# Four-layer graph network on one core: order of the weights' transfers, clearing of the record buffer, unit bases and first product

**Profiler page.** How to read it: one execution, slowest core, us unless ns; L and a number is a source line. 1 busy time by engine, 2 the same in 40 slices (tenths; PEclk the granted TensorE clock), 3 DMA queues, 4 the chain that set the end, 5 groups by cost and what they waited for, 6 DMA issues and landing times. The chain is left out here.

```text
span 1132.4 us, 23101 instructions
## 1 busy us (share of the span) xinstructions
PE 1055.1 (93%) x7185; PEld 763.3 (67%) x7217; DVE 719.7 (64%) x1710; ACT 480.1 (42%) x1210; POOL 430.4 (38%) x350
## 2 busy tenths in 40 slices
PE   4999979899999999999948999999999879999998
PEld 2444447768787887877836777777777756954883
DVE  7759879845215115125167999999999768613753
ACT  3010039833114123023046777777777426712650
POOL 5777777015082272280006645654565100000000
PEclk9999989979999999999968999999999989999999
DMA  8010000022031032020026666665665320000000
GB/s 283 10 46 9 9 10 8 1 112 75 1 111 74 0 111 74 17 94 0 1 75 164 187 170 169 175 187 154 160 157 158 59 75 1 1 1 1 1 1 37
DMA packets 66720, 84.35 MB, mean 74 GB/s; under 512 B 37937, under 2 KB 41073, under 8 KB 66418
## 3 DMA queue, kind: packets, MB, share of 16 engines
q0 software_dynamic: 15616, 39.34, 12.9%
q1 hardware_dynamic: 51058, 44.43, 12.8%
HBM read 78.29 MB, written 5.44 MB: 74 GB/s over the span
## 5 line engine op out<-in xcount | busy, mean ns | idle before, releaser
L1071 POOL DMA_INDIRECT shared<-xup_dram,rb x144 | 139.8, 971 | 142.3 <-DMA rb<-records 66.4
L1187 PE MATMUL bank<-msg,ohy 128*64 128x128 f32 x1440 | 180.5, 277 | 0.5 <-DVE acc L1411 0.3
L1190 PE MATMUL bank<-msg,ohy 128*64 128x128 f32 x1440 | 180.6, 277 | 0.0
L1187 PEld LDWEIGHTS bank<-msg,ohy 128*64 128x64 f32 x1440 | 154.7, 137 | 37.0 <-issue 36.7
L1190 PEld LDWEIGHTS bank<-msg,ohy 128*64 128x64 f32 x1440 | 154.7, 137 | 0.0
L294 POOL DMA_INDIRECT records<-rec,pos_i x128 | 137.8, 1077 | 40.8 <-issue 39.7
L1293 ACT ACTIVATE ohy<-oh,rb 128x64 f32<-128x64 f32 x576 | 146.3, 333 | 10.6 <-DVE oh L1387 6.2
L1401 DVE TENSOR_TENSOR msg<-bank,shared 128x768 f32<-128x768 f32 x144 | 135.6, 942 | 0.0
L336 PE MATMUL bank<-ohs,ohd 128*128 128x512 bf16 x480 | 112.0, 386 | 5.2 <-DVE ohs L529 3.2
L336 PEld LDWEIGHTS bank<-ohs,ohd 128*128 128x128 bf16 x512 | 50.6, 99 | 66.7 <-DVE ohs L529 4.8
L172 POOL TENSOR_SCALAR wA_hi<-stage 128x2048 fp32r<-128x2048 f32 x7 | 13.4, 1914 | 168.6 <-PE bank L736 168.6
(11 more groups left out here) (291 smaller groups left out, 2294.7 us busy)
## 6 DMA issues: line engine op xcount, KB each, us to landing
w_sb<-in_L_gnn_W_dram SPq DMA_DIRECT2D x12, 512.0 KB
stage<-in_L_gnn_Wq_dram SPq DMA_DIRECT2D x4, 1024.0 KB, 5.1
stage<-in_L_gnn_Wk_dram SPq DMA_DIRECT2D x4, 1024.0 KB, 7.1
stage<-in_L_gnn_Wv_dram SPq DMA_DIRECT2D x4, 1024.0 KB, 5.0
stage<-in_L_gnn_Wskip_dram SPq DMA_DIRECT2D x4, 1024.0 KB, 5.1
stage<-in_L_gnn_Wlin_dram SPq DMA_DIRECT2D x4, 1024.0 KB, 5.3
shared<-xup_dram,rb POOLq DMA_INDIRECT x144, 3.7
records<-rec,pos_i POOLq DMA_INDIRECT x128
```

The costliest lines, as they stand in the source:

```text
L1071: pool.indirect_dma_start(sg[:, i, :], None, xup_dram.ap()[:, :], bass.IndirectOffsetOnAxis(ap=rb[:, b, i, R_SRC:R_SRC + 1].bitcast(I32), ...
L1187: pe.matmul(bank[0:GW, col * MUL:(col + 1) * MUL], rows[:, y, :], m[:, blk, :], start=(k == 0 and n in (0, 4)), stop=(k == FT - 1 and n >= ...
L1190: mm = pe.matmul(bank[GW:P, col * MUL:(col + 1) * MUL], rows[:, y, :], m[:, blk, :], start=(k == 0 and n == 0), stop=(k == FT - 1 and n == ...
```

**Starting point.**

- time, median of 3 runs: 1131.8 us (1130.33 to 1133.0)
- profiled execution, its own time: 1134.47 us
- its span: 1132.4 us
- granted TensorE clock, mean: 0.971 of full
- TensorE busy: 1055.1 us (93%)
- VectorE busy: 719.7 us (64%)
- ScalarE busy: 480.1 us (42%)
- GpSimd busy: 430.4 us (38%)
- granted clock, 20.5 to 28 us: 0.64
- granted clock, 226 to 232 us: 0.62
- granted clock, 232 to 237.6 us: 0.50
- granted clock, 577 to 583 us: 0.50

**Computes.**

```python
edge_index = jnp.stack([src, dst])
x = _layernorm(x + _L0_gnn_ref(x, edge_index, W, a))
x = _layernorm(x + _L1_gnn_ref(x, edge_index, Wq, bq, Wk, bk, Wv, bv, Wskip, ...))
x = _layernorm(x + _L2_gnn_ref(x, edge_attr_4, edge_attr_8, edge_index, ...))
x = _layernorm(x + _L3_gnn_ref(x, edge_index, ...))

def _L0_gnn_ref(x, edge_index, W, a):
    mask = jnp.zeros((n, n), dtype=bool).at[src, dst].set(True)
    xh = jnp.einsum('hoi,ni->hno', W, x)
    e = jnp.where(mask, s_i[:, :, None] + s_j[:, None, :], 0.0)
    att = jax.nn.softmax(leaky(e), axis=2)
    return jnp.einsum('hij,hjo->hio', att, xh)

def _L1_gnn_ref(...):          # first product of every head: q = x @ Wq + bq
    alpha = jnp.einsum('ehc,ehc->eh', q[dst], k[src]) / np.sqrt(OUT_DIM)
    ...

def _L2_gnn_ref(...):
    x0, x1 = _lin_irreps(x0, x1, W_up0, W_up1)      # the feature weights, wup
    for W in (W_mlp1, W_mlp2, W_mlp3):
        h = SILU_2MOM * silu(h @ W / sqrt(W.shape[0]))
    tpw = h @ W_mlp4 / sqrt(W_mlp4.shape[0])
    s0, s1 = x0[sender], x1[sender]                 # gathered per edge
    ...
    msg0 = jax.ops.segment_sum(m0, receiver, num_segments=num_nodes)
```

**Modification.** The transfers of `wup` go ahead of those of `wm4` and of the second pair's edge features and get a semaphore of their own, which TensorE waits for instead of all six transfers; the output weights are waited for later. `fill` is cleared by a ScalarE activation with scale 0 instead of a GpSimd memset. The three instructions for `ubase` go from ahead of the first one-hots to behind the low parts of two weight matrices. The layer-0 statistics are taken node block by node block, the first two ahead of the last two results. Layer 1's first product waits for the rows of `xT_lo` one by one. The low part of `h3` of the first pair is computed after one gather instead of three.

```diff
--- before.py
+++ after.py
@@ -269,10 +269,9 @@
                     pool.affine_select(out=tri[:, :], in_=ones[:, :], compare_op=ALU.is_gt, fill=0.0, base=0,
                                        pattern=[[1, P]], channel_multiplier=-1).then_inc(s_ident, 1)
 
-                    pool.memset(fill[:, :, :], 0.0).then_inc(s_fillset, 1)
+                    pool.memset(rec[:, :, R_DST + 1:], 0.0).then_inc(s_rec, 1)
                     pool.wait_ge(s_fillset, 1)
                     pool.memset(fill[:, :, R_DST:R_DST + 1], -1.0).then_inc(s_fillset, 1)
-                    pool.memset(rec[:, :, R_DST + 1:], 0.0).then_inc(s_rec, 1)
                     pool.wait_ge(s_idx, 32)
                     pool.tensor_copy(rec[:, :, R_SRC].bitcast(I32), src_i[:, :]).then_inc(s_rec, 1)
                     pool.wait_ge(s_att, 32)
@@ -417,6 +416,9 @@
                     act.sem_inc(s_ts, 4)
                     act.sem_inc(s_xTc, 2)
                     act.sem_inc(s_ex, 2)
+                    act.wait_ge(s_v0, 1)
+                    act.activation(fill[:, :, :], iota[:, None, 0:REC].to_broadcast([P, NU * UNIT // P, REC]), ACT.Copy,
+                                   scale=0.0).then_inc(s_fillset, 1)
                     for n in range(2 * KB):
                         act.wait_ge(s_t0, n + 1)
                         t = xT if n < KB else w0T
@@ -517,12 +519,6 @@
                     s.link(dve.tensor_reduce(pos_f[:, :], scan_g[:, :, :].rearrange("p g t -> p t g"), AX.X, ALU.add))
                     dve.tensor_copy(pos_i[:, :], pos_f[:, :]).then_inc(s_pos, 1)
 
-                    s.link(dve.tensor_tensor(ub_c[:, :, :], iota[:, 0:NF, None].to_broadcast([P, NF, NG]),
-                                             sc[:, 2, None, :].to_broadcast([P, NF, NG]), ALU.is_ge))
-                    s.link(dve.tensor_reduce(ub_f[:, :], ub_c[:, :, :], AX.X, ALU.add))
-                    s.link(dve.tensor_scalar(ubase[:, :], ub_f[:, :], float(ACC_W), -float(ACC_W), ALU.mult, ALU.add))
-
-
                     def one_hots(tile, k):
                         dve.wait_ge(s_ohfree, tile + 1)
                         dve.tensor_scalar(ohd[:, k, :], iota_h[:, :], dst_f[:, bass.ds(tile, 1)], None, ALU.is_equal)
@@ -542,6 +538,10 @@
 
                     low_weights(0)
                     low_weights(1)
+                    s.link(dve.tensor_tensor(ub_c[:, :, :], iota[:, 0:NF, None].to_broadcast([P, NF, NG]),
+                                             sc[:, 2, None, :].to_broadcast([P, NF, NG]), ALU.is_ge))
+                    s.link(dve.tensor_reduce(ub_f[:, :], ub_c[:, :, :], AX.X, ALU.add))
+                    s.link(dve.tensor_scalar(ubase[:, :], ub_f[:, :], float(ACC_W), -float(ACC_W), ALU.mult, ALU.add))
                     with dve.Fori(ET // 16 + 1, ET // 8) as i:
                         for k in range(4):
                             one_hots(i * 4 + k, k)
@@ -639,11 +639,11 @@
                     with dve.Fori(1, H0 - 1) as h:
                         head(h)
                     head(H0 - 1, last=True)
-                    for c in (2, 3):
-                        for part in range(2):
-                            result(H0 - 1, c, part)
-                    dve.wait_ge(s_y, 4 * H0 + 2)
-                    for c in range(NB):
+                    for c in range(NB):
+                        if c >= 2:
+                            for part in range(2):
+                                result(H0 - 1, c, part)
+                        dve.wait_ge(s_y, 4 * (H0 - 1) + c + 3)
                         sums(dve, s, y0[:, c, :], c)
                     layernorm(dve, s, s_ln0, s_ln0r, y0, xs, s_lnx0)
 
@@ -722,9 +722,8 @@
                             mm = pe.transpose(ps[4 + k][:, c * P:(c + 1) * P], xs[:, c, k * P:(k + 1) * P], ident[:, :])
                         mm.then_inc(s_xT0, 1)
                     pe.wait_ge(s_bT, 2)
-                    pe.wait_ge(s_free, KB)
-
-                    def product(bank, left, lcols, right, start=True, stop=True, wait_last=None):
+
+                    def product(bank, left, lcols, right, start=True, stop=True, wait_last=None, by_rows=False):
 
 
 
@@ -732,6 +731,8 @@
                         for k in range(KB):
                             if k == KB - 1 and wait_last:
                                 wait_last()
+                            if by_rows:
+                                pe.wait_ge(s_free, k + 1)
                             for n, (a, b) in enumerate(SPLIT_PASSES):
                                 mm = pe.matmul(bank, left[a][:, k, lcols], right[b][:, k, :],
                                                start=(start and k == 0 and n == 0),
@@ -750,8 +751,12 @@
                         for job, w, base in ((0, wA, GQ), (1, wB, GK)):
                             pe.wait_ge(s_split, i * 5 + job + 6)
                             for c in range(KB):
-                                bank_free(base + c)
-                                product(ps[4 + c][:, :], w, slice(c * P, (c + 1) * P), xT_s).then_inc(s_full, 1)
+                                if base == GQ and c == 0:
+                                    pe.wait_ge(s_free, i * GROUPS + 1)
+                                else:
+                                    bank_free(base + c)
+                                product(ps[4 + c][:, :], w, slice(c * P, (c + 1) * P), xT_s,
+                                        by_rows=(base == GQ and c == 0)).then_inc(s_full, 1)
                         for c in range(NB):
                             bank_free(GS + c)
                             if c == 0:
@@ -986,6 +991,7 @@
                 sem(n) for n in ("s_x2", "s_x3in", "s_wm", "s_upd", "s_lows"))
             s_ln1a, s_ln1ar, s_ln1b, s_ln1br, s_ln2, s_ln2r = (
                 sem(n) for n in ("s_ln1a", "s_ln1ar", "s_ln1b", "s_ln1br", "s_ln2", "s_ln2r"))
+            s_wup = sem("s_wup")
             s_w4, s_gate_pe, s_o2c, s_flx = (sem(n) for n in ("s_w4", "s_gate_pe", "s_o2c", "s_flx"))
             STEPS, COPIES = 4, 7
             NEXT_AT, SECOND_AT = {0: 2, 3: 3}, {4: 0, 5: 1}
@@ -1015,11 +1021,11 @@
                         rows = slice(u * HID, (u + 1) * HID)
                         sp.dma_start(wmB[rows, rows], wm2).then_inc(s_wm, 16)
                         sp.dma_start(wmC[rows, rows], wm3).then_inc(s_wm, 16)
-                    load_input(1, 1)
-                    sp.dma_start(wup[:, 0, :], wup0).then_inc(s_w2, 16)
-                    sp.dma_start(wup[:, 1, :], wup1).then_inc(s_w2, 16)
+                    sp.dma_start(wup[:, 0, :], wup0).then_inc(s_wup, 16)
+                    sp.dma_start(wup[:, 1, :], wup1).then_inc(s_wup, 16)
                     for half in range(2):
                         sp.dma_start(wm4_sb[half * HID:(half + 1) * HID, :], wm4).then_inc(s_w2, 16)
+                    load_input(1, 1)
                     for j, w in enumerate((wout0, wout1)):
                         sp.dma_start(wout[:, j, :, :], w.rearrange("(k p) v -> p k v", p=P)).then_inc(s_w2, 16)
 
@@ -1102,7 +1108,7 @@
                     pool.wait_ge(s_xup, 16 * NB)
                     for i in range(PT):
                         gather(0, 0, i)
-                        if i == 2:
+                        if i == 0:
                             low_h3(0, 0)
                     pair(0, 0, 0)
                     with pool.Fori(0, PAIRS // 2 - 1) as j:
@@ -1209,7 +1215,7 @@
                     pe.wait_ge(s_lows, 5)
                     edge_mlp(0, 0, 0, 0)
                     edge_mlp(0, 0, 0, 1)
-                    pe.wait_ge(s_w2, 16 * 6)
+                    pe.wait_ge(s_wup, 32)
                     for c in range(NB):
                         turn_features(pe, c)
                         if c:
@@ -1245,6 +1251,7 @@
                                                   acc[0:GW, j * ACC_W + 4 * MUL:(j + 1) * ACC_W], ident[0:GW, 0:GW])
                         mm.then_inc(s_mT2, 1)
                     pe.wait_ge(s_mT2a, 5)
+                    pe.wait_ge(s_w2, 16 * 4)
                     pe.wait_ge(s_mT2v, 4)
                     for c in range(NB):
                         nodes = slice(c * P, (c + 1) * P)
@@ -1367,7 +1374,7 @@
                             low_hidden(0, 1)
                         dve.wait_ge(s_up, c + 1)
                         dve.tensor_scalar(xup[:, c, :], ps[c][:, :], MUL ** -0.5, None, ALU.mult).then_inc(s_upd, 1)
-                    dve.wait_ge(s_w2, 16 * 6)
+                    dve.wait_ge(s_w2, 16 * 4)
                     c4 = SILU_2MOM * HID ** -0.5
                     s.mark(dve.tensor_scalar(wm4_sb[:, 0:3 * MUL], wm4_sb[:, 0:3 * MUL], c4, None, ALU.mult))
                     s.link(dve.tensor_scalar(wm4_sb[:, 3 * MUL:], wm4_sb[:, 3 * MUL:], c4 * 3.0 ** -0.5, None, ALU.mult))
```

**Outcome.** Run time went down by 1.3%.

The changed kernel takes 1118.3 us (median of three runs, 1117.75 to 1118.3) against 1131.8 before. The ratio is 0.9871 with a 95% interval of 0.9832 to 0.9911, which is 14.6 us at its centre. One execution of the kernel before differs from the next by up to 9 us (1126.61 to 1135.77 over 17 runs on one chip), so the moments of the trace say more about single parts than the times do.

What follows compares the result with a forecast made beforehand. TensorE, busy 93% of the span, was taken as the bound, so only idle or half-clock stretches at stage seams could be won. The terms sum to -11.5 us, half a microsecond given back: 1120.8 us, range 1117.5 to 1125.5.

Steps and rivals of the forecast that it cites:

- The clock at the start: First one-hot products of layer 0: without the 3.17 us gap ahead, up to 2 us of half clock may go; 1 counted.
- The earlier start: Start of layer 0: first one-hot product near 19.2 instead of 23.64 us, -4.4; about 2.5 from the clear moved to ScalarE.
- The unit bases: Start of layer 0: three instructions moved away leave 2.0 us more; they fit VectorE's 9.4 us idle during the projection.
- The layer norm: End of layer 0: two statistics of 0.62 us move ahead, but TensorE's bias matmuls end just before VectorE; -0.3 us.
- Layer 1's first product by rows: Second layer's start: rows remove the 1.80 us wait for the last `xT_lo`, -1.8, and 0.7 more for an earlier clock rise.
- Layer 2: Third layer: TensorE's 3.28 us wait for transfers queued ahead goes, shifting projection, store and gather; low half of `h3` worth little; -3.3.
- The half microsecond given back: Third layer: half a microsecond returned to the sum for gathers that now queue behind the low half of `h3`.
- The way it might have ended slower: Gathers land after VectorE asks and TensorE's clock halves some 15 us more in the seams: about 1135 us; slower 0.03.

Runs made afterwards that it cites:

- a second comparison: The changed kernel once more, unaltered, beside the kernel before on the same chip: 1118.78 us, ratio 0.9886 (0.9845 to 0.9927).
- four changed kernels: The changed kernel once more (1118.78 us) and three of the four with parts put back, all but the one with its start undone; each shows 4.8 us.
- four other traces: Profiles of the changed kernel once more and the three with parts other than the rows put back; first product 3.3 us after the first transpose.

**Why the prediction was wrong: right places, too small a sum.**

The prediction said 1120.8 us, 11.0 less than before, with a range from 1117.5 to 1125.5. The changed kernel took 1118.3 us, but the ratio of 0.9871, applied to the 1131.8 before, makes 1117.2, just below the range: a gain of 13.5 to 14.6 us, 12.9 in a second comparison. The direction and the places were right. The sum was short, and the step that failed is the term for TensorE's clock at the start: it was counted as one microsecond, and it is 2.9. That the time fell 0.3 us outside the range and not inside is within the spread; that the term was too small is not.

The main cause of the gain is the start of layer 0, where GpSimd's clear of the buffer `fill` had held VectorE up and the unit bases stood ahead of the first one-hot matrices. With both put back alone the changed kernel took 1125.6 us, 7.0 us more by the ratios, and all its six runs lie above all seven of the changed kernel. In the traces the projection of layer 0 comes 6.7 us earlier than before (47.4 against 54.1 us): 3.8 us of earlier start and 2.9 us of clock.

- **The clock at the start.** One microsecond was counted for it, "up to 2" allowed. It was 2.9: the same one-hot products took 27.6 us at full clock against 30.5. Fourteen products of zeros in the gap of the kernel before brought 27.7 us with nothing started earlier, so the idle time is the cause. It varies: behind the same 3.17 us gap the changed kernel with its start undone lost 1.7 us, still more than was counted. The page "TensorE: Matmul & The Clock Gate" of the Trainium skill, section "Wait — 56ns, not 53.3ns?", gives 426.7 and 215.7 ns from one 512-column product to the next at either level; the traces agree with 0.43 and 0.22 us.
- **The earlier start.** It was put at 4.4 us in all, 2.5 from the clear and 2.0 from the unit bases. The whole was right: the first one-hot product comes 3.8 us earlier in the trace of the result and up to 4.6 in three others with both parts. The split was not. Two runs that differ in the clear alone start it at 24.10 and 20.18 us, 3.9 us apart; their times are 1125.6 and 1119.91 us. VectorE's casts took 0.23 us instead of 2.47, as forecast, and 2.48 again with the clear back on GpSimd. What was overlooked is a second meeting of the two engines: GpSimd's subtraction (2.36 us) now falls on VectorE's first one-hot matrix, which takes 1.83 us instead of 0.35. The page "SBUF — State Buffer" of the Trainium skill, section "SBUF: two separate sides", says that VectorE in a two-port mode and GpSimd take an exclusive lock on one port pair and the loser waits for the whole instruction. The traces agree in their times, though they do not show the mode: the two casts of before end within 0.2 us of GpSimd's clear (5.57 us), and the slow matrix ends 0.14 us behind the subtraction (19.32 us).
- **The unit bases.** They were counted as 2.0 us, their own duration. With them alone put back the first one-hot product came 0.4 to 1.1 us later, since most of them fit into time in which VectorE waited anyway, and the gap of 2.06 us cost 1.7 us of clock. Both the reason and the size were off, in opposite directions. In the time, 1.5 us, this is not clear of the spread. That they fit into VectorE's idle time during the projection was right: it still idles 7.9 us there.
- **The layer norm.** It was forecast that TensorE's bias products end together with VectorE, so that moving two statistics ahead wins 0.3 us. In the trace of the result the step from the bias products to layer 1 shrank from 6.4 to 5.9 us. But the 5.53 us of the bias products were themselves lengthened by a half clock (granted clock 0.65 over them): at full clock they take 3.67 us, and then VectorE ends the stage. In such executions the step is 6.4 us with the old order (the kernel before with zeros in its gap) and 4.8 with the new one (four changed kernels), 1.6 us less. So this term was too small as well. That all of it comes from the statistics was not tried alone.
- **Layer 1's first product by rows.** 1.8 us and 0.7 for the clock were forecast. The trace has 2.3 us from the first transpose to the first product (3.1 against 5.4), 2.1 in four other traces, and 1.6 us behind it. With the four rows waited for together again the kernel took 1120.78 us, 2.7 us more by the ratios and not clear of the spread. The wait is shown. The clock part is not: the first products ran at half clock in four of five executions with the rows, for 2.1 to 2.7 us against 3.5 and 3.7 in two without, and not at all in a third without. That is near the forecast 0.7 and not clear of the spread.
- **Layer 2.** 3.3 us were forecast for the wait for transfers. The transposes come 3.4 us earlier within the layer; with the order of transfers put back alone that distance returned (15.4 us) and the kernel took 1122.27 us, 4.0 us more by the ratios, with overlapping intervals. The gathers behind the low half of `h3` cost nothing: VectorE's messages follow without a wait. The half microsecond given back for them was not needed. From the first gather to the first product with `h3` it takes 4.4 to 4.8 us with the low half ahead and 5.1 without, so this part is worth about half a microsecond.
- **The way it might have ended slower**, late gathers and a clock at half for 15 us more, did not come: the message stage, from the first scatter product to the first transpose behind it, takes 292.4 us against 292.5.

What the terms don't hold is the spread of the profiled executions. Their spans differ by 16.2 us where the times differ by 13.5; the one of the kernel before took 1134.47 us, 2.7 above its median. How much half clock single executions have is part of that spread; how much of it, was not measured.

**What to carry to other kernels.**

A wait on TensorE had two prices here: its own length, and the half clock behind it. Read both from the windows. A duration read at half clock may shrink, and another engine may then end the stage. Before counting an instruction moved away, ask what the engine would have waited for anyway. An instruction on an engine that seems idle (GpSimd's clear of 3 us) may hold up another's: look whether a small operation nearby takes ten times its usual time. One profiled execution is not enough for the clock at a seam: the same kernel showed it once at full and once at half. Where a queue of transfers is issued in order, put first what TensorE asks for first, and wait for it by itself.

**What the runs showed of the hardware.**

An idle time of 2.06 us on TensorE ahead of the one-hot products (unit bases put back) was followed by a half clock that cost 1.7 us, one of 3.17 us by one that cost 1.7 us (start undone) or 2.9 us (kernel before), and idle times of 0.84 and 0.85 us (changed kernel) by none. With products of zeros in the gap of 3.17 us the granted clock was 1.00 behind it. In that run the clock came back to full while TensorE waited for `xT_lo`, as its windows show (the second and third have 0.22 and 0 us of TensorE work):

```profile
232.00:233.00 1.00, 1.00 (x6) 0.82 (x4) 0.71 (x2) 0.74 (x2) 0.00 (x0) 0.50 0.98 401
233.00:234.00 1.00, 0.22 (x2) 0.00 (x0) 0.80 (x2) 0.60 (x2) 0.00 (x0) 0.55 0.94 361
234.00:235.00 1.00, 0.00 (x0) 0.00 (x0) 1.00 (x3) 0.00 (x0) 0.00 (x0) 1.00 1.04 403
235.00:236.50 1.50, 1.47 (x6) 1.24 (x7) 0.92 (x3) 0.00 (x0) 0.00 (x0) 1.00 0.94 329
```
